# Delta rule: compact state with one product per head on 32-row tiles, four sequences of a turn in one step instead of two pairs

## The diff under test

`S` keeps only the four 32x32 blocks of each sequence, one under the other. `through_state` makes one product per sequence and head (16 in a step, each on 32 rows of the array, the result of each head in a bank of its own) instead of one per sequence (4 in a step). The copy to S needs no mask. Both pairs become one group, so `us`, `qs` and S are each written by one operation of twice the sequences. `WQ` and `O` are no longer double buffered, and `attend` now stands ahead of `add_state` in TensorE's order.

```diff
-        PAIRS, PB = 2, GB // 2
+        PAIRS, PB = 1, GB
...
-        S = sb("S", [D, GB, D])
-        diag = sb("diag", [D, D])
-        WQ, SP_ = ([pb(f"{n}{k}", [P, 512]) for k in range(PAIRS)] for n in ("WQ", "SP"))
-        O = [pb(f"O{m}", [P, GB, D]) for m in range(2)]
+        S = sb("S", [D, GB, DH])
+        zero = sb("zero", [CH, D])
+        WQ = pb("WQ", [P, H, 512])
+        SP_ = pb("SP", [P, 512])
+        O = pb("O", [P, GB, D])
...
-                if b == 0 and tt >= 2:
-                    pe.wait_ge(o_ready, tt - 1)
+                if b == 0 and tt:
+                    pe.wait_ge(o_ready, tt)
...
-                pe.wait_ge(s_ready, state(g, n - 1, k))
-                if n >= 3:
-                    pe.wait_ge(qs_ready, step(g, n - 2, k))
+                pe.wait_ge(s_ready, state(g, n - 1))
+                if n >= 2:
+                    pe.wait_ge(qs_ready, step(g, n - 1, k))
                 elif g:
                     pe.wait_ge(qs_ready, g * STEPS)
-                q = half(n)
+                q = half(k)
                 for b in range(PB * k, PB * (k + 1)):
-                    ins = pe.matmul(WQ[k][q:q + 2 * CH, (b % PB) * D:(b % PB + 1) * D], wq[m][b][:, n, :, :].rearrange("d x i -> d (x i)"), S[:, b, :], start=True, stop=True)
+                    for h in range(H):
+                        hd = slice(h * DH, (h + 1) * DH)
+                        ins = pe.matmul(WQ[q:q + 2 * CH, h, b * DH:(b + 1) * DH], wq[m][b][hd, n, :, :].rearrange("d x i -> d (x i)"), S[hd, b, :], start=True, stop=True)
                 ins.then_inc(ws_done, 1)
...
                     if g + 1 < TURNS:
                         u_part(g + 1, n // TPS, n % TPS)
+                    if tt:
+                        attend(tt - 1, c)
                     if n < CPS - 1:
                         for k in range(PAIRS):
                             add_state(g, n, k)
                     else:
                         pe.wait_ge(ua_ready, (g + 1) * STEPS)
-                    if tt:
-                        attend(tt - 1, c)
...
-                            u = us[m][r, PB * k:PB * (k + 1), t, :]
-                            dve.tensor_tensor(u, two(WQ[k][q:q + CH, 0:PB * D]), u, ALU.add).then_inc(ua_ready, 1)
+                            u = us[m][r, PB * k:PB * (k + 1), t, :].rearrange("p b (h d) -> p h b d", h=H)
+                            ws = WQ[half(k):half(k) + CH, :, PB * k * DH:PB * (k + 1) * DH].rearrange("p h (b d) -> p h b d", d=DH)
+                            dve.tensor_tensor(u, ws, u, ALU.add).then_inc(ua_ready, 1)
                     if n < CPS - 1:
-                        for k in range(PAIRS):
-                            dve.wait_ge(s_done, state(g, n, k))
-
-                            held = SP_[k][:, 0:PB * DH].rearrange("p (b d) -> p b d", b=PB).unsqueeze(2).to_broadcast([D, PB, H, DH])
-                            mask = diag[:, :].rearrange("p (h d) -> p h d", h=H).unsqueeze(1).to_broadcast([D, PB, H, DH])
-                            dve.tensor_tensor(S[:, PB * k:PB * (k + 1), :].rearrange("p b (h d) -> p b h d", h=H), held, mask, ALU.mult).then_inc(s_ready, 1)
+                        dve.wait_ge(s_done, state(g, n))
+                        dve.tensor_copy(flat(S[:, :, :]), SP_[:, 0:GB * DH]).then_inc(s_ready, 1)
```

More of the change, by code:

```diff
@@ L705, in step, with state, half @@
             return g * STEPS + (n - 1) * PAIRS + k + 1
-        def state(g, n, k):
-            return g * STEPS + n * PAIRS + k + 1
+        def state(g, n):
+            return g * (CPS - 1) + n + 1
         def rows(c):
             return slice(c * CH, (c + 1) * CH)
-        def half(n):
-            return 2 * CH * (n % 2)
+        def half(k):
+            return 2 * CH * k
         @block.sync
@@ L742, in _ @@
         def _(pool):
[L743 to L747, removed]
+            pool.memset(zero[:, :], 0.0).then_inc(consts, 1)
         @block.tensor
@@ L787, in attend @@
                     for c in range(CPT):
-                        ins = pe.matmul(O[tt % 2][rows(c), b, hd], aT[m][b][rows(c), h * TPS + t, :], us[m][rows(c), b, t, hd], start=True, stop=True)
+                        ins = pe.matmul(O[rows(c), b, hd], aT[m][b][rows(c), h * TPS + t, :], us[m][rows(c), b, t, hd], start=True, stop=True)
                 if b == GB - 1:
@@ L810, in add_state @@
                     if g:
-                        pe.wait_ge(s_ready, g * STEPS)
+                        pe.wait_ge(s_ready, g * (CPS - 1))
                 else:
@@ L816, in add_state @@
                         hd = slice(h * DH, (h + 1) * DH)
-                        ins = pe.matmul(SP_[k][hd, (b % PB) * DH:(b % PB + 1) * DH], kk[m][b][r, t, hd], us[m][r, b, t, hd],
-                                        start=(n == 0 and b % PB == 0), stop=False, skip_group_check=True)
-                ins.then_inc(s_done, 1)
+                        ins = pe.matmul(SP_[hd, b * DH:(b + 1) * DH], kk[m][b][r, t, hd], us[m][r, b, t, hd],
+                                        start=(n == 0 and b == 0), stop=False, skip_group_check=True)
+                if k == PAIRS - 1:
+                    ins.then_inc(s_done, 1)
             for b in range(GB):
@@ L851, in _ @@
         def _(dve):
-            dve.wait_ge(consts, 1 + H)
             def output(tt):
@@ L857, in output @@
                 dve.wait_ge(stored[tt % 2], 16 * (tt // 2))
-                dve.tensor_tensor(oo[tt % 2][:, :, :], O[tt % 2][:, :, :], qs[tt % 2][:, :, :], ALU.add).then_inc(o_ready, 1)
+                dve.tensor_tensor(oo[tt % 2][:, :, :], O[:, :, :], qs[tt % 2][:, :, :], ALU.add).then_inc(o_ready, 1)
             for g in range(TURNS):
@@ L863, in _ @@
                     t, c = n // CPT, n % CPT
-                    r, q = rows(c), half(n)
-                    two = lambda ap: ap.rearrange("p (b d) -> p b d", b=PB)
+                    r = rows(c)
                     if n:
@@ L897, in through @@
             def through(g, n, k):
-                tt, r, q = TPS * g + n // CPT, rows(n % CPT), half(n)
+                tt, r, q = TPS * g + n // CPT, rows(n % CPT), half(k)
                 if tt >= 2:
@@ L901, in through @@
                 act_e.wait_ge(ws_done, step(g, n, k))
-                act_e.activation(qs[tt % 2][r, PB * k:PB * (k + 1), :], WQ[k][q + CH:q + 2 * CH, 0:PB * D].rearrange("p (b d) -> p b d", b=PB),
-                                 ACT.Copy).then_inc(qs_ready, 1)
-            act_e.wait_ge(consts, 1 + H)
+                act_e.activation(qs[tt % 2][r, PB * k:PB * (k + 1), :].rearrange("p b (h d) -> p h b d", h=H),
+                                 WQ[q + CH:q + 2 * CH, :, PB * k * DH:PB * (k + 1) * DH].rearrange("p h (b d) -> p h b d", d=DH), ACT.Copy).then_inc(qs_ready, 1)
+            act_e.wait_ge(consts, 1)
             for b in range(GB):
@@ L918, in _ @@
                             act_e.wait_ge(o_ready, tt - 1)
-                        act_e.activation(qs[0][rows(0), :, :], diag[0:CH, :].unsqueeze(1).to_broadcast([CH, GB, D]), ACT.Copy, scale=0.0)
+                        act_e.activation(qs[0][rows(0), :, :], zero[:, :].unsqueeze(1).to_broadcast([CH, GB, D]), ACT.Copy, scale=0.0)
                     if c == CPT - 1 and g + 1 < TURNS:
```

## What the kernel has to compute

```python
def step(S, inp):                      # S: 32 x 32 for each sequence and head
    q_i, k_i, u_i, w_i = inp
    attn = jnp.where(causal, q_i @ jnp.swapaxes(k_i, -1, -2), 0.0)
    u_adj = u_i - w_i @ S
    o_i = q_i @ S + attn @ u_adj
    return (S + jnp.swapaxes(k_i, -1, -2) @ u_adj, o_i)
```

## The kernel as it stood

| what | value |
|---|---|
| profiled execution, its own time / its span | 1966.73 / 1965.0 us |
| first and last copy of the state to S start at | 614.6 and 860.3 us |
| granted TensorE clock, 640 to 672, 704 to 736, 768 to 800, 832 to 864 us | 0.58, 0.50, 0.77, 0.50 |
| VectorE operations from 832 to 864 us (last turn) | 41 |
| VectorE output add, 128x512 (one at 762.16 us) | 0.68 us |
| TensorE busy / VectorE busy over the span | 60% / 67% |

### Its profile

How to read it: one execution, slowest core, us unless ns; L and a number is a source line. 1 busy time by engine, 2 the same in 40 slices (tenths; PEclk the granted TensorE clock), 3 DMA queues, 4 the chain that set the end, 5 groups by cost and what they waited for, 6 DMA issues and landing times. The chain is left out here.

```text
span 1965.0 us, 44920 instructions
## 1 busy us (share of the span) xinstructions
PE 1172.6 (60%) x15815; PEld 944.5 (48%) x15815; DVE 1307.0 (67%) x3205; ACT 677.4 (34%) x1459; POOL 997.4 (51%) x1187
## 2 busy tenths in 40 slices
PE   5777730450016788852433443679999747777785
PEld 4555520340005677741323332569999714444453
DVE  5778738879952343437796787935555568888884
ACT  4545420230001222211211210035555326766686
POOL 5575648608800000004352342678888587888851
PEclk8767655795555656655565565979999868888898
DMA  5232479575138363025110003012222111111100
GB/s 161 91 137 88 149 110 216 110 147 139 32 87 201 90 149 84 20 69 151 37 49 22 22 22 117 1 49 71 71 71 71 50 38 26 35 36 40 34 21 22
DMA packets 284963, 153.94 MB, mean 78 GB/s; under 512 B 171776, under 2 KB 250624, under 8 KB 284656
## 3 DMA queue, kind: packets, MB, share of 16 engines
q1 hardware_dynamic: 246512, 119.15, 24.1%
q0 software_dynamic: 8416, 17.25, 3.4%
q10 hardware_dynamic: 29856, 15.18, 3.3%
HBM read 91.16 MB, written 60.36 MB: 77 GB/s over the span
## 5 line engine op out<-in xcount | busy, mean ns | idle before, releaser
L1351 DVE TENSOR_TENSOR ex_hid<-ex_hp,ex_b 128x512 f32<-128x512 f32 x135 | 93.4, 692 | 97.8 <-PE ex_hp L1401 97.4
L1500 POOL DMA_INDIRECT tl_yk<-scratch_ys,slots x128 | 133.7, 1045 | 36.1 <-issue 35.2
L981 POOL MEMSET ao_mhalf<- 128x16 f32 x1 | 0.1, 116 | 296.0 <-POOLq L672 296.0
L1328 POOL DMA_INDIRECT ex_xin<-scratch_c,row_of x135 | 131.7, 976 | 33.1 <-issue 32.4
L1401 PE MATMUL ex_hp<-ex_xT,ex_w1s 128*128 128x128 f32 x1080 | 145.3, 278 | 4.7 <-POOL ex_w1s L1335 4.2
L1410 PE MATMUL ex_yp<-ex_w,ex_hT 128*128 x1080 | 144.5, 277 | 0.7 <-ACT ex_hT L1378 0.6
L1401 PEld LDWEIGHTS ex_hp<-ex_xT,ex_w1s 128*128 128x128 f32 x1080 | 133.9, 195 | 5.2 <-issue 5.2
L1410 PEld LDWEIGHTS ex_yp<-ex_w,ex_hT 128*128 128x128 f32 x1080 | 132.0, 193 | 1.8 <-issue 1.1
L1378 ACT ACTIVATE ex_hT<-ex_hid 128x512 f32<-128x512 f32 x135 | 85.2, 631 | 132.2 <-DVE ex_hid L1351 126.5
L760 PE MATMUL dr_UP<-dr_vb,dr_tT 32*32 32x32 f32 x2048 | 43.9, 231 | 142.9 <-DMA dr_kb<-scratch_kb 136.2
L664 PE MATMUL fi_F<-fi_toep,fi_vst 128*128 128x192 f32 x256 | 50.8, 345 | 127.6 <-DVEq L607 95.7
(11 more groups left out here) (323 smaller groups left out, 3646.4 us busy)
## 6 DMA issues: line engine op xcount, KB each, us to landing
fi_toep<-in_fir_pad SPq DMA_DIRECT2D x32, 384.0 KB, 3.6
scratch_ys<-ex_ys SPq DMA_DIRECT2D x135, 64.0 KB
fi_vwin<-scratch_v SPq DMA_DIRECT2D x16, 512.0 KB, 11.3
scratch_v<-di_vt SPq DMA_DIRECT2D x16, 256.0 KB, 2.2
scratch_vb<-di_vb SPq DMA_DIRECT2D x16, 256.0 KB, 2.0
scratch_k<-di_kt SPq DMA_DIRECT2D x16, 256.0 KB, 2.4
scratch_kb<-di_kb SPq DMA_DIRECT2D x16, 256.0 KB, 2.8
scratch_qT<-di_kq SPq DMA_DIRECT2D x16, 256.0 KB, 3.2
```

The lines of the kernel that those rows point to most:

```text
L1328: pool.indirect_dma_start(out=xin[j % DEEP][:, :], out_offset=None, in_=tokens, in_offset=bass.IndirectOffsetOnAxis(ap=res["row_of"][:, j: ...
L1351: dve.tensor_tensor(hid[i % 2][:, :, :], h_ps[i % 2][:, :, :], by_channel, ALU.add).then_inc(hid_ready, 1)
L1500: pool.indirect_dma_start(out=yk[b % 2][:, n, t, :], out_offset=None, in_=scr["ys"], in_offset=bass.IndirectOffsetOnAxis(ap=res["slots"][: ...
```

## Timing with the edit

Run time went up by 1.2%.

The kernel after takes 1987.72 us (median of four, 1985.32 to 1988.89) against 1964.81 us for the kernel before on the same chips: a ratio of 1.012, with an interval of 1.009 to 1.0151. It is slower by about 23 us. The profiled executions had spans of 1965.0 and 1983.6 us.

The account below looks back on a forecast made before the run. TensorE's order bounds the first three turns, the S-to-S chain the last; steps of about 4.2 instead of 4.9 us at half clock give 20 us, the last turn 6 us; taken as 24 us: 1943 us, range 1925 to 1962.

Parts of the forecast that it names:

- the idle stretch: TensorE's issue wait, 0.94 us a step; with 80 products for 68, 1.18 times as often, costing 0.2 us a step.
- an earlier line of the same form: Products whose heads share columns but not rows: 1792 records in 26.4 us, 15 ns each, used to forecast the state product.
- The state product: In each delta-rule step, its 32 records should take about 0.6 us at half clock against 1.97 us.
- One add of 0.68 us: VectorE's two adds of 0.41 us become one of about 0.68 us; attend fills the wait left by lost pair overlap.
- the copy: The copy to S in each step falls from 0.76 us to an estimated 0.25 us.
- The last turn: Bound by the chain from S to S, about 3.3 us a step; 15 steps save about 0.4 us each, 6 us.
- The clock: Some two thirds of 45 steps at half clock, saving there only, give 20 us; at full clock about no change.
- The rival given in the prediction: Sixteen state products run one after another, as long as before; longer add costs 0.46 us a step, 28 us; slower 0.09.

## Review

### Why the prediction was wrong

The prediction was 1943 us, a gain of 24 us; the kernel took 1987.72 us, a loss of 23 us.

The main cause: in the three turns that prepare a next one, TensorE is held by the arrival of its own instructions, and splitting the state product by heads put 48 more into each step, 320 instead of 272. These instructions come in packets of 16 KB, some 255 in each. TensorE stopped at nearly each packet: 58 packets 3.9 us apart, with 81.1 us of stops of over 0.5 us, against 49 packets and 35.1 us before. Steps grew from 4.2 or 4.3 us to between 4.6 and 5.1 us.

Four changed kernels show it. The products that prepare the next turn's w stand off the chain through the state. Making 12 of them twice in the kernel before, 48 instructions a step more, made it slower by a ratio of 1.0154. Leaving 12 of the 16 out of the kernel after, 48 instructions a step fewer, brought it from a ratio of 1.012 to the kernel before to 0.997 (1962.8 us). With as few instructions, but longer products that keep TensorE busy 37 us more, it took 1963.9 us. And with 4 wide products in place of the 16, more work in fewer instructions, the ratio was 1.0009. So in the kernel after what counts is the number of instructions, and not how long they execute, as long as that leaves stops to fill.

The step that failed is the sum's treatment of the idle stretch. It took 0.94 us as a fixed cost that comes 1.18 times as often with 80 products in place of 68, so 0.2 us a step, and kept all of the saved execution as gain: 4.2 us a step instead of 4.9. But the stretch is the rest of a fetch that runs beside the execution. When the products between two fetches get shorter the stretch gets longer: per packet it was 0.7 us before (35.1 over 49) and 1.4 us after (81.1 over 58). So shorter products gave nothing back in these turns, and the added instructions cost a longer step. The rows of before held the sign of this: at clock 1.00, with faster execution, the stretch was 1.15 us instead of 0.94 us, and the prediction used the two numbers as two constants. It had seen that the stretch came as if after a fixed number of instructions; that was right.

Point by point:

- The products of the heads do run beside each other, as an earlier line of the same form showed. The state product took 1.08 us instead of the forecast 0.6 us, against 1.97 us: its 32 weight loads of 64 columns took 0.94 to 0.97 us, 32 loads of 32 columns 0.52 us. The earlier line had weights of 32 columns, and the prediction overlooked that.
- One add of 0.68 us was right; the copy took 0.29 us, 0.25 us was estimated.
- The last turn, held by the chain from S to S and not by code, gained 0.28 us a step (3.26 to 2.98 us), where 0.4 us was forecast. This part of the theory stands.
- The clock was taken as two thirds at half speed; it was 0.50 in all of the three turns. That is not what made the kernel slower: with 48 instructions a step fewer and longer products it was faster than the kernel before (ratio 0.9977), still at 0.50 and with TensorE busy 179.9 us where the kernel after had 130.8 us.
- The rival given in the prediction, products that run one after another as long as before, gave 1995 us. That this is near the measured time is luck: the product took little more than half as long.
- Moving the products inside a chunk (`attend`) ahead of the state's update neither cost nor saved time that shows: with them put back the ratio was 1.0115 against 1.012.

The limit is not always there. When the kernel before prepared w in 4 products of 128 columns instead of 16 of 32, the stops went away (one of over 0.5 us) and the time did not fall (ratio 1.0034), since execution filled the step. What sets the 1.4 us between the end of a packet and the next instruction was not tried and stays open; so does why a packet starts only 1.2 us after TensorE has gone on.

### What to carry to other kernels

On an engine that runs many small instructions, count them as a cost of their own: look whether the idle stretches that nothing released come once for each fetch of code, and if so compare the time between fetches with the execution between them. Where the execution is the shorter one, shorter instructions save nothing and more of them cost; wider products that execute longer can be faster. A change that splits a product to save time should be paid for by fewer instructions elsewhere in the same stretch of code.

### What the runs showed of the hardware

- TensorE's code came in packets of 16 KB, one for some 255 instructions, and no two in the eight traces started less than 3.2 us apart. A packet started 1.2 us after TensorE had gone on from its last stop, and TensorE went on 1.4 us after the packet's end (medians).
- Two fetches of 16 KB were 3.5 us apart in a quiet stretch of the kernel after (ten intervals from 797.39 to 832.37 us) and 4.8 us apart while the next turn's data was loaded (eight intervals from 704.12 to 742.36 us, DMA share 0.87 in 704 to 736 us). That the loads cause this was not tried.
- Weight loads of 64 columns on 32 rows, four row groups in turn, started 23 ns apart on average (32 took 0.94 us, the length of the last one included), those of 32 columns 12 ns apart (32 in 0.52 us); 128 columns on one row group 0.21 us apart (8 in 1.78 us). All are at clock 0.50.
- The kernel after with wide products kept TensorE busy for 192.97 of 199 us and was granted 0.50 there; the kernel before was granted 0.61 in the same window with 164.55 us busy:

```profile
613.00:812.00 199.00, 192.97 (x5924) 0.50 0.45 107
```

```profile
613.00:812.00 199.00, 164.55 (x6322) 0.61 0.45 108
```

The kernel after had the least busy time in this window, 130.75 us, and was granted 0.50 too. In these three the granted clock does not follow the busy time.
